# Transformer block kernel: the second feed-forward product in split fp16 parts instead of fp32, its operand split on GpSimd, and constant vectors in three DMAs

## The diff under test

The gelu's result is kept whole in fp32 in one of two small buffers, and GpSimd makes its high fp16 part (a copy) and its low part (a subtraction); ScalarE's gelu now waits for the low part of two chunks before. The second feed-forward product takes the three fp16 terms, and its weights go through the same splitting as the other slabs, as a tenth slab, in place of a load of their own. The vectors, the bias rows and the rotary tables are packed on the host into three arrays, each loaded by one DMA. The first layernorm's statistics come ahead of the condition's arithmetic on VectorE, and ScalarE's first affine waits for the condition instead. The moments of the static schedule are other ones throughout.

```diff
-UNIT_TIME = {"unit": 0.96, "parts": 1.21, "rope add": 3.48}
-NORM_TIME = {"stats": 0.5, "pow": 0.86, "norm": 1.35, "lnT": 2.49, "affine": 2.76, "bias": 2.58, "ln high": 3.48,
+UNIT_TIME = {"unit": 0.98, "parts": 1.2, "rope add": 3.48}
+NORM_TIME = {"stats": 0.5, "pow": 0.5, "norm": 1.35, "lnT": 2.49, "affine": 2.76, "bias": 2.46, "ln high": 3.48,
              "ln low": 3.57}
-V_TIME = {"v copy": 0.02, "v high": 0.6, "v low": 0.78}
+V_TIME = {"v copy": 0.02, "v high": 0.6, "v low": 1.26}
-GELU_TIME = 0.5
-EVEN_TIME = {"wo": [1.5, 3.38], "ln": 0.06, "ff": 2.99, "v": [4.62, 4.88, 6.69, 6.99], "hidden": [7.17, 8, 8.07,
-             9.12], "out": [9.97, 10.57], "store": 11.02}
-ODD_TIME = {"wo": [3.82, 4.52], "ctx": 0, "ln": 4.26, "v": [5.08, 5.6, 6.94, 7.8]}
+EVEN_TIME = {"wo": [1.69, 3.43], "ln": 0, "ff": 3, "v": [4.62, 4.88, 6.69, 6.99], "hidden": [7.27, 7.93, 8.07, 8.64],
+             "out": [9.46, 10.53], "store": 11.37}
+ODD_TIME = {"wo": [3.82, 4.52], "ctx": 0, "ln": 4.26, "v": [4.68, 5.75, 7.02, 7.77]}
+HIDDEN_TIME = {"gelu": 0.5, "h split": 0.71}
...
-    for i in range(FIRST_SLABS, 9):
+    for i in range(FIRST_SLABS, 10):
         put(i - FIRST_SLABS + SPLIT_TIME, "split", i)
...
-        w_2 = sb("w_2", [P, FF // P, D])
+        w_2 = parts("w_2", [P, FF // P, D])
...
-        h_T = sb("h_T", [P, FF // P, N])
+        h_whole = sb("h_whole", [P, 2, CHUNK])
+        h_space = sb("h_space", [P, 2, FF // P, N], F16)
+        h_T = [h_space[:, i] for i in range(2)]
...
-        STAGE = [0, 1, 2, 0, 1, 0, 1, 0, 1]
+        STAGE = [0, 1, 2, 0, 1, 0, 1, 0, 1, 0]
...
-            load(w_2[:], t["L0_xcond_ff_w2"].rearrange("(t p) n -> p t n", p=P), w_2_loaded)
...
-            pool.wait_ge(vectors_loaded, 16 * VECTOR_LOADS)
+            pool.wait_ge(vectors_loaded, 16 * 2)
...
+            def hidden_split(b, x):
+
+                j = HIDDENS.index(x)
+                m = 2 * x[1]
+                high, low = [h[:, m:m + 2, :].rearrange("p m n -> p (m n)") for h in h_T]
+                pool.wait_ge(gelu_made, hidden_no(b, j))
+                pool.sem_inc(pool_passed, 1)
+                pool.wait_ge(bank_filled, filled(b - (1 if j < 4 else 0), BANK_USES.index(
+                    ("out", HIDDENS[j - 4][0], x[1] // 2))))
+                pool.sem_inc(pool_passed, 1)
+                nc.gpsimd.tensor_copy(high, h_whole[:, j % 2]).then_inc(hidden_high, 1)
+                pool.wait_ge(hidden_high, hidden_no(b, j))
+                nc.gpsimd.tensor_tensor(out=low, in0=h_whole[:, j % 2], in1=high,
+                                        op=ALU.subtract).then_inc(hidden_ready, 1)
...
-            condition()
-            dve.wait_ge(rope_loaded, 16 * 4)
-            dve.wait_ge(cond_ready, 2)
...
                             layernorm_stats(ib, it, x)
+                            if isinstance(b, int) and b == -1 and x == ("ln", 0):
+                                condition()
+                                dve.wait_ge(rope_loaded, 16)
+                                dve.wait_ge(cond_ready, 2)
...
-            for dst, src in vector_loads(t, bias_row, vec, ff_b1):
-                act.dma_start(dst, src, allow_slow_non_contiguous=True).then_inc(vectors_loaded, 16)
-            for x in "qk":
-                act.dma_start(rope_cos[x][:], t[f"rope_cos_{x}"]).then_inc(rope_loaded, 16)
-                act.dma_start(rope_sin[x][:], t[f"rope_sin_{x}"]).then_inc(rope_loaded, 16)
+            act.dma_start(columns[:], t["columns"]).then_inc(vectors_loaded, 16)
+            act.dma_start(bias_rows[:], t["bias_rows"].unsqueeze(0).broadcast_to(
+                [P, len(ROWS), D])).then_inc(vectors_loaded, 16)
+            act.dma_start(rope[:], t["rope"]).then_inc(rope_loaded, 16)
...
+                if isinstance(b, int) and b == -1:
+                    act.wait_ge(cond_ready, 2)
...
-                act.wait_ge(bank_filled, filled(b - (1 if j < 4 else 0), BANK_USES.index(
-                    ("out", HIDDENS[j - 4][0], x[1] // 2))))
+                act.wait_ge(hidden_ready, hidden_no(b, j - 2))
                 for i in range(2):
-                    last = nc.scalar.activation(h_T[:, m + i, :], bank_of(w)[:, i * N:(i + 1) * N],
+                    last = nc.scalar.activation(h_whole[:, j % 2, i * N:(i + 1) * N], bank_of(w)[:, i * N:(i + 1) * N],
                                                 ACT.Gelu, bias=ff_b1[:, m + i:m + i + 1], scale=1.0 / W_SCALE)
...
-                pe.wait_ge(w_2_loaded, 16)
-                pe.wait_ge(gelu_made, hidden_no(b, HIDDENS.index((s, 2 * half + 1))))
-                tiles = range(half * FF_HALF, (half + 1) * FF_HALF)
+                pe.wait_ge(w_split, SPLIT["ff_w2"])
+                pe.wait_ge(hidden_ready, hidden_no(b, HIDDENS.index((s, 2 * half + 1))))
                 for tt in range(TT):
-                    for m in tiles:
-                        last = nc.tensor.matmul(dst[:, tt * D:(tt + 1) * D], h_T[:, m, tt * P:(tt + 1) * P],
-                                                w_2[:, m, :], start=m == tiles[0], stop=m == tiles[-1])
+                    for m in range(FF_HALF):
+                        last = product(dst[:, tt * D:(tt + 1) * D],
+                                       [a[:, half * FF_HALF + m, tt * P:(tt + 1) * P] for a in h_T],
+                                       [a[:, half * FF_HALF + m, :] for a in w_2], m == 0, m == FF_HALF - 1)
```

More of the change, by code:

```diff
@@ L136, in make_schedule @@
                 put(t0 + times["hidden"][j], "bank", ("hidden", slot, j))
-                put(t0 + times["hidden"][j] + GELU_TIME, "gelu", (slot, j))
+                for kind, lag in HIDDEN_TIME.items():
+                    put(t0 + times["hidden"][j] + lag, kind, (slot, j))
             for half in range(2):
@@ L174, in offset @@
         return PASS_IT[x[0]] - (x[0] == NPASS - 1)
-    if kind in ("hidden", "out", "gelu", "store"):
+    if kind in ("hidden", "out", "gelu", "h split", "store"):
         return -1
@@ L204 @@
                 if (x < 2 * PAIRS + at_pair(kind) if kind in PAIR_TIME else offset(kind, x) - wrap == -1)) + 1
[L206 to L217, removed]
+VECTORS = ("ln1_w", "ln1_b", "g1_b", "b1_b", "ln2_w", "ln2_b", "g2_b", "b2_b", "ca_lnc_w", "ca_lnc_b")
+ROWS = ("sa_bo", "ca_bo", "ff_b2")
+COLUMNS = KT * len(VECTORS) + FF // P
 def block_kernel(nc, t):
@@ L239, in block_kernel @@
         w_1 = parts("w_1", [P, KT, FF])
-        w_2 = sb("w_2", [P, FF // P, D])
[L241 to L246, removed]
+        w_2 = parts("w_2", [P, FF // P, D])
+        columns = sb("columns", [P, COLUMNS])
+        vec = {x: columns[:, KT * i:KT * (i + 1)] for i, x in enumerate(VECTORS)}
+        ff_b1 = columns[:, KT * len(VECTORS):]
+        bias_rows = sb("bias_rows", [P, len(ROWS), D])
+        bias_row = {x: bias_rows[:, i, :] for i, x in enumerate(("self", "cross", "ff"))}
+        rope = sb("rope", [P, 4, N])
+        rope_cos = {x: rope[:, i, :] for i, x in enumerate("qk")}
+        rope_sin = {x: rope[:, 2 + i, :] for i, x in enumerate("qk")}
         ident = sb("ident", [P, P])
@@ L295, in block_kernel @@
         staging = [v[1][:].rearrange("p i t n -> p (i t n)").bitcast(F32),
-                   h_T[:].rearrange("p m n -> p (m n)"),
+                   h_space[:].rearrange("p i m n -> p (i m n)").bitcast(F32),
                    turned_space[:].rearrange("p i j a n -> p (i j a n)").bitcast(F32)]
-        STAGE = [0, 1, 2, 0, 1, 0, 1, 0, 1]
+        STAGE = [0, 1, 2, 0, 1, 0, 1, 0, 1, 0]
         def slab(name, hl, k=None, first=0, rows=P, copies=1):
@@ L308, in block_kernel @@
                  slab("sa_wo", w_o["self"]), slab("ca_wq", w_q["cross"]), slab("ca_wkv", w_kv["cross"], 0, 0),
-                 slab("ca_wkv", w_kv["cross"], 1, P, DC - P, 2), slab("ca_wo", w_o["cross"]), slab("ff_w1", w_1)]
+                 slab("ca_wkv", w_kv["cross"], 1, P, DC - P, 2), slab("ca_wo", w_o["cross"]), slab("ff_w1", w_1),
+                 slab("ff_w2", w_2)]
         SPLIT = {("q", "self"): 1, ("k", "self"): 3, ("wo", "self"): 4, ("q", "cross"): 5, ("k", "cross"): 7,
-                 ("wo", "cross"): 8, "ff_w1": 9}
+                 ("wo", "cross"): 8, "ff_w1": 9, "ff_w2": 10}
         bank = [pb(f"bank{i}") for i in range(BANKS)]
@@ L318, in block_kernel @@
         slab_loaded = [sem(f"slab_loaded{i}") for i in range(len(staging))]
-        w_high_made, w_split, w_2_loaded = sem("w_high_made"), sem("w_split"), sem("w_2_loaded")
+        w_high_made, w_split = sem("w_high_made"), sem("w_split")
         x_loaded = [sem(f"x_loaded{s}") for s in range(SLOTS)]
@@ L339, in block_kernel @@
         o_high_made, o_T_ready = sem("o_high_made"), sem("o_T_ready")
-        gelu_made = sem("gelu_made")
+        gelu_made, hidden_high, hidden_ready = sem("gelu_made"), sem("hidden_high"), sem("hidden_ready")
         sp_passed, dve_passed, pool_passed, act_passed = (
@@ L347, in block_kernel @@
```

(33 more changed lines are left out.)

## What the kernel has to compute

```python
attn_in = _adaln(x, cond, ln1_w, ln1_b, g1_w, g1_b, b1_w, b1_b)
x = _attn(attn_in, attn_in, sa_wq, sa_wkv, sa_wo, sa_bo) + x
cross_in = _adaln(x, cond, ln1_w, ln1_b, g1_w, g1_b, b1_w, b1_b)
ctx_n = _ln(context, ca_lnc_w, ca_lnc_b)
x = _attn(cross_in, ctx_n, ca_wq, ca_wkv, ca_wo, ca_bo) + x
ffn_in = _adaln(x, cond, ln2_w, ln2_b, g2_w, g2_b, b2_w, b2_b)
h = jax.nn.gelu(ffn_in @ ff_w1 + ff_b1, approximate=False)   # 256 x 1024
x = h @ ff_w2 + ff_b2 + x                                    # 1024 x 256
```

## The kernel as it stood

| | |
|---|---|
| device time, median of 3 | 1656.67 us (1652.37 to 1658.17) |
| the profiled execution, time / span | 1657.69 us / 1655.2 us |
| TensorE busy | 1454.5 us, 88% |
| VectorE busy | 1313.7 us, 79% |
| ScalarE busy | 1300.1 us, 79% |
| GpSimd busy | 853.7 us, 52% |
| busy from 600 to 800 us (of 200): TensorE, VectorE, ScalarE, GpSimd | 184.81, 170.41, 168.49, 111.78 us |
| TensorE idle before the scores (line 1210), for VectorE's low part of the probabilities (line 815) | 98.2 us |
| mean granted TensorE clock | 0.964 |

### Profiler output for the unedited kernel

One profiled execution on the slowest core, in us unless ns is written; L12 is line 12 of the kernel. 1 busy time (PEld: TensorE's weight loads), 2 busy tenths in 40 slices (PEclk: granted clock), 3 DMA queues, 4 the chain that ended last, 5 costly groups with the idle time before them and its releaser, 6 DMA issues. The chain is left out here.

```text
span 1655.2 us, 39171 instructions
## 1 busy us (share of the span) xinstructions
PE 1454.5 (88%) x11874; PEld 1026.9 (62%) x11874; DVE 1313.7 (79%) x2650; ACT 1300.1 (79%) x3991; POOL 853.7 (52%) x807
## 2 busy tenths in 40 slices
PE   1667899999899989999899989999899999997865
PEld 1335566767576766667576766767576666665544
DVE  2476998988889888998889888898889898887451
ACT  1374889898888979888788978888798989888281
POOL 2616466564636556464637566474646656452501
PEclk9859999999999999999999999999999999998878
DMA  6283776766666666766666676766666677665251
GB/s 210 89 188 93 159 150 138 156 142 148 137 151 139 143 140 136 156 148 143 139 144 148 145 135 142 148 146 144 136 133 154 139 152 149 139 154 104 77 89 26
DMA packets 597157, 228.03 MB, mean 138 GB/s; under 512 B 545600, under 2 KB 562896, under 8 KB 596432
## 3 DMA queue, kind: packets, MB, share of 16 engines
q1 hardware_dynamic: 587792, 220.29, 60.8%
q10 hardware_dynamic: 9152, 5.13, 1.1%
HBM read 19.82 MB, written 4.19 MB: 15 GB/s over the span
## 5 line engine op out<-in xcount | busy, mean ns | idle before, releaser
L914 ACT ACTIVATE ps_scores<-ps_scores,neg_max 128x256 f32<-128x256 f32 x1024 | 459.4, 454 | 64.7 <-DVE neg_max L801 63.3
L927 ACT ACTIVATE probs<-ps_scores,row_inv 128x256 f16<-128x256 f32 x1024 | 400.6, 479 | 115.6 <-DVE row_inv L807 103.2
L815 DVE SCALAR_TENSOR_TENSOR probs<-ps_scores,row_inv,probs 128x256 f16<-128x256 f32 x1024 | 423.4, 477 | 30.7 <-ACT probs L927 26.5
L1210 PE MATMUL ps_scores<-k_T,q_T 64*128 64x256 f32 x2048 | 302.4, 412 | 110.3 <-DVE probs L815 98.2
L801 DVE TENSOR_REDUCE neg_max<-ps_scores 128x4 f32<-128x1024 f32 x256 | 311.3, 1216 | 10.3 <-PE ps_scores L1210 9.9
L1210 PEld LDWEIGHTS ps_scores<-k_T,q_T 64*128 64x128 f32 x2048 | 185.5, 191 | 174.8 <-DVE probs L815 84.3
L628 POOL TENSOR_TENSOR rstd<-var_eps,minus_half 128x2 f32<-128x2 f32 x64 | 45.6, 712 | 402.7 <-DVE var_eps L740 383.2
L1230 PE MATMUL ps_o<-turned_space,v 128*64 128x256 f16 x3072 | 229.6, 288 | 9.4 <-DVE o_parts L795 5.9
L643 POOL TENSOR_TENSOR q_T<-x_cos,swap 128x512 f32<-128x512 f32 x128 | 162.1, 1267 | 139.5 <-DMA swap<-x_sin 127.0
L914 ACT ACTIVATION_READ_ACCUMULATOR ps_scores<-ps_scores,neg_max 128x1 f32 x1024 | 218.8, 214 | 0.0
L1230 PEld LDWEIGHTS ps_o<-turned_space,v 128*64 128x64 f16 x3072 | 155.2, 114 | 101.0 <-issue 85.9
(11 more groups left out here) (123 smaller groups left out, 3263.3 us busy)
## 6 DMA issues: line engine op xcount, KB each, us to landing
swap<-x_sin SPq DMA_DIRECT2D x512, 128.0 KB, 2.5
x_in<-in_x SPq DMA_DIRECT2D x16, 256.0 KB, 2.7
turned_space<-probs SPq DMA_TRANSPOSE x256, 4.4
out<-x_res ACTq DMA_DIRECT2D x16, 256.0 KB, 2.5
c_in<-in_ctx SPq DMA_DIRECT2D x16, 192.0 KB, 2.4
v<-in_L_xcond_sa_wq SPq DMA_DIRECT2D x1, 1024.0 KB, 9.8
h_T<-in_L_xcond_sa_wkv SPq DMA_DIRECT2D x1, 1024.0 KB, 11.1
turned_space<-in_L_xcond_sa_wkv SPq DMA_DIRECT2D x1, 1024.0 KB, 13.1
```

The lines of the kernel that those rows point to most:

```text
L815: last = nc.vector.scalar_tensor_tensor(out=probs_16[j][:, 1, a * N:(a + 1) * N], in0=ps_scores[j][:, a * N:(a + 1) * N], scalar=row_inv[: ...
L914: last = nc.scalar.activation(block, block, ACT.Exp, bias=neg_max[:, j, a:a + 1], accum_out=row_sum[:, j, a:a + 1])
L927: last = nc.scalar.activation(probs_16[j][:, 0, a * N:(a + 1) * N], ps_scores[j][:, a * N:(a + 1) * N], ACT.Copy, scale=row_inv[:, j, a:a ...
L1210: last = nc.tensor.matmul(ps_scores[g % 2][:, at:at + N], q[rows, s, tt * P:(tt + 1) * P], k[rows, s, :], start=True, stop=True)
```

## A guess before measuring

The prediction took TensorE as the fullest engine, partly waiting for VectorE's probabilities. From 1656.7 us it took 24 for fills and 17 for the start, added 3 and 4, stated 1619.7, and leaned to 1618 us, between 1598 and 1640.

## Measured

The edit hardly moved the run time (-0.34%).

| | before | after |
|---|---|---|
| device time, median of 20 runs each, side by side | 1658.06 us | 1652.25 us (1647.9 to 1659.64) |
| ratio | | 0.9966, 95% interval 0.9953 to 0.9979 |
| span of the profiled execution | 1655.2 us | 1650.8 us |
| TensorE busy | 1454.5 us | 1417.0 us |
| GpSimd busy | 853.7 us | 956.2 us |

A forecast was written before the change was run, and what follows sets the result against it.

The forecast's parts named there:

- TensorE's fill falls from 3.72 to 2.78 us, 30 us in all, and 80% of it passes on: Second feed-forward product: 32 fills, each 0.94 us shorter on TensorE, the fullest engine; 24 us of the 30 counted as gain.
- The sum: Whole kernel: 1656.7 - 24 - 17 + 3 + 4, stated as 1619.7 us.
- GpSimd's 113 us of splits lie off the path but for 3 us: GpSimd: 64 splits of 0.61 + 1.16 us fit mostly into its idle time; 3 us of late rotary additions and values.
- 1.7 us off for the new moments: Static schedule: the forecast leans from 1619.7 us a little lower, to 1618, for the new moments.
- The first product opens near 27 us: Start: few DMAs and statistics first open the first product near 27 instead of 46.58 us; 17 us counted as gain.
- 4 us for the tenth slab and the longer tail: Weight splitting and tail: a tenth slab and one more GpSimd stage ahead of the last product cost 4 us together.
- The rival that was named: GpSimd's in-order queue delays next scores at half of 64 splits, 57 us more, about 1677 us; chance of slower 0.04.

## Looking back

### Why the prediction was wrong

**The outcome and its main cause.** The kernel became 5.8 us faster, 1652.25 against 1658.06 us, instead of about 39 (1618 us forecast). The earlier start by itself gives as much, 7.5 us by the medians. The shorter second product gave almost nothing in the loop, because the steps that hold it are bounded twice, by TensorE and by ScalarE, and the change relieves only one. In the three steps at the start of an even pass the kernel before has TensorE busy for 19.95 us and ScalarE for 19.50 us of 20.92 (means over six bodies; steps 0 to 2 of each). ScalarE's time there holds the gelus and the changes of its function table, 1.28 us each, there and back. Once its fills are short, TensorE waits for the gelu to empty a bank. The waits in the whole trace (who, for what, us in total, times, longest us), first the kernel before, then the changed kernel:

```profile
PE bank L1177 <- ACT h_T L982: 1.4, 1, 1.4
PE bank L1096 <- ACT h_T L982: 0.5, 1, 0.5
```

```profile
PE bank L1105 <- ACT h_whole L1001: 29.0, 41, 1.2
PE bank L1105 <- POOL h_space L624: 6.0, 16, 1.3
```

That is 29.0 us against 1.9, as much as the 30 us that the fills gave up. Not all of it is the fills' doing: with the fp32 product on the new moments the waits for the gelu are already 18.5 us. GpSimd's split, the other suspect, holds TensorE for 6.0 us and the gelu for 0.8. Runs that leave out work of one engine show both bounds:

| kernel | time, us | against before | steps 0 to 2, us | TensorE busy | ScalarE busy |
|---|---|---|---|---|---|
| before | 1658.06 to 1659.68 | | 20.92 | 19.95 | 19.50 |
| 59 us of the fp32 fills left out | 1645.07 | -14.6 | 20.89 | 17.43 | 19.48 |
| Identity for Gelu, no table loads | 1643.54 | -14.5 | 19.64 | 19.64 | 15.30 |
| the changed kernel | 1652.25 | -5.8 | 21.28 | 19.08 | 20.04 |
| the changed kernel, Identity for Gelu | 1615.88 | -42.2 | 19.10 | 17.90 | 15.77 |

Taking 59 us from TensorE or 78 us of table loads from ScalarE gives under 15 us either way. The same table loads taken from the changed kernel give 36 us. Of the 42 us of the last row the new start gives 7.5; whether the new moments have a part in the rest was not run apart from the fills. The profile with 59 us left out is that of its slowest execution, and shows only 4.8 of the 14.6 us.

**"TensorE's fill falls from 3.72 to 2.78 us, 30 us in all, and 80% of it passes on."** The size of the fill was right to the digit. The share of 80% was the step that failed, the largest term of the sum: with half of each fp32 fill left out, 15 of 59 us passed on, a quarter. And of the change's own 30 us, 3.8 us a body, almost none reached the body: the start alone has bodies of 188.6 us in its trace and the changed kernel 188.4, against 187.0 before. The busy shares over 200 us, 184.81 for TensorE and 168.49 for ScalarE, hid it: they average steps in which ScalarE has little to do with those in which it holds the gelus and their table loads. The prediction gave no row for its 80%, and named VectorE as the engine that would be waited for; it did not weigh ScalarE.

**The sum.** The terms as stated, 1656.7 - 24 - 17 + 3 + 4, make 1622.7 and not 1619.7; the 3 us for GpSimd were not added. The corrected sum still lies 30 us below the measured time.

**"GpSimd's 113 us of splits lie off the path but for 3 us."** The 113 us of instructions were right. How little of it lies on the path depends on where the schedule puts the second product. With the moments of before in the changed kernel, the product waits 1.55 us for GpSimd's low part, TensorE's granted clock falls to 0.51 for 3.4 us behind most of these gaps, and the kernel takes 1671.40 us, slower than before. With the new moments the wait ahead of the product is 0.25 us; in the whole trace TensorE waits 6.0 us for the low part instead of 26.0. The prediction took 1.7 us off for the new moments; they are worth 15 to 19 us to the changed kernel. The kernel with the new start and the new moments but the fp32 product took 1658.19 us, 6 us more than with the start alone, 1652.16. So the sum is: start 7.5 us gained, new moments 5 to 6 lost, fp16 part with those moments 4 to 6 gained again, which is about the size of its interval. What the new moments cost by themselves was read only from this difference of two runs, each with an interval of about 3.5 us to either side; the profiled bodies of the two are both 188.6 us and do not show it, so its place stays open.

**"The first product opens near 27 us", and 17 us are gained.** The first product opened at 34.56 us, 12.0 us earlier. Two things were missed. GpSimd's first normalizing had its statistics at 12 us, but stood 13.14 us for TensorE. TensorE counts up, one by one, the bank fills that do not exist in the ramp, and does so only behind its wait for the condition: 41 semaphore instructions from 19.9 to 26.0 us, and the count that GpSimd needs comes at 25.0. So the condition held GpSimd until 20 us and the empty counts for 5 us more. Then its two instructions took 4.96 us instead of 2.43, beside VectorE's weight splits. And not all of the lead is kept: the start alone, put into the kernel before, led by 12 us up to step 48 and finished 7.5 us ahead by the medians, 6 by the ratio, where 17 us were counted.

**"4 us for the tenth slab and the longer tail."** The changed kernel's lead falls from 13.3 to 9.9 us in the first sixteen steps, where the start alone keeps its 12.1 and the start with new moments and nine slabs loses 2.5 us. So the slab and the splitting together are worth about 1 us there. The tail became shorter: from the last affine to the store 1633.41 to 1652.61 us before, 1630.31 to 1648.13 after, 1.4 us less.

**The rival that was named**, GpSimd delaying the scores to about 1677 us, did not come with the new moments. A time near it came with the old ones, 1671.40 us, though through the second product rather than through the rotary additions.

### What to carry to other kernels

Before a saving on the fullest engine is counted, take the windows of just the steps that hold it and look for the engine that is second there. Here TensorE had 19.95 and ScalarE 19.50 of 20.92 us; 59 us less on the one or 78 us less on the other gave 15 us, while the same 78 us gave 36 where TensorE's fills were short already. Where an in-order engine gets a product with a new producer ahead of it, move the product as well: the same code was 12 us slower than before or 6 us faster by its place in the schedule. Look for small waits ahead of matmuls that then run at half clock, for empty semaphore counts that stand in front of a first wait, and for table loads of ScalarE in the stretch that one wants to shorten.

### What the runs showed of the hardware

**Behind some short waits TensorE runs at half clock.** In the changed kernel with the old moments a stretch of 2.26 us with 0.66 us of matmuls was followed by 3.4 us at a granted clock of 0.51, the level of 1.2 GHz, and in the kernel before 4 us with 0.61 + 1.31 us of matmuls by 2 us at 0.50. It did not happen each time: of twelve like waits of 1.55 us, nine had it behind them and three had not. A step with it took 9.9 to 10.1 us and one without 8.4, so such a wait can cost twice its own length.

**VectorE's subtractions of two SBUF operands stand still beside an addition on GpSimd.** The timeline of step 19 of body 3 with only the start changed, VectorE and then GpSimd:

```profile
756.02 0.42 DVE L738 TENSOR_TENSOR ctx_T_low<-y_T,ctx_T_high 128x256 f16<-128x256 f32 x1
756.45 1.39 DVE L738 TENSOR_TENSOR ctx_T_high<-y_T,ctx_T_high 64x256 f16<-64x256 f32 x1
```

```profile
756.04 1.52 POOL L636 TENSOR_TENSOR k_T<-x_cos,swap 128x512 f32<-128x512 f32 x1 [5.80 <-DMA swap<-x_sin]
```

In the kernel before the GpSimd addition began at 764.38 and took 1.26 us, and the same two VectorE instructions:

```profile
765.00 0.93 DVE L749 TENSOR_TENSOR ctx_T_low<-y_T,ctx_T_high 128x256 f16<-128x256 f32 x1
765.94 0.42 DVE L749 TENSOR_TENSOR ctx_T_high<-y_T,ctx_T_high 64x256 f16<-64x256 f32 x1
```

An instruction of 0.42 us alone takes 0.93 or 1.39 us, and ends about 0.3 us after GpSimd's. The two VectorE instructions take 1.36 us together before and 1.82 us with only the start changed; that is 0.5 of the 0.6 us by which step 19 grew, from 5.88 to 6.48 us in the means. The Trainium skill, SBUF — State Buffer, section "SBUF: two separate sides", says that VectorE and GpSimd share one pair of ports under an exclusive lock, which a VectorE instruction with two SBUF inputs takes part in when GpSimd's instruction reads SBUF. The trace agrees: both VectorE instructions here read two SBUF operands, GpSimd's addition reads SBUF too, and the one that meets it ends about 0.3 us behind it in both traces.

**A table load of ScalarE costs its 1.28 us and little more here.** The timeline of the kernel before:

```profile
660.85 0.20 ACT L918 ACTIVATE row_sum<-row_sum 128x4 f32<-128x4 f32 x1
661.08 1.28 ACT L982 ACT_TABLE_LOAD   x1
...
662.37 0.84 ACT L982 ACTIVATE h_T<-bank,ff_b 128x256 f32<-128x256 f32 x2
```

From the end of the scaling at 661.05 us to the start of the gelu at 662.37 us is 1.32 us. The Trainium skill, ScalarE: Activation LUTs, section "What ACT_TABLE_LOAD costs", has the same 1283 ns for the load and adds a drain of about 1380 ns to each switch. No such drain stands in this timeline, and the measurement decides: 61 loads are 78 us.
